# Issuing the loads of the routed rows from ScalarE's queue instead of SyncE's

## The diff under test

The function that issues a load moves from SyncE's program into ScalarE's, with the waits that it had. The first three loads of a stage stand ahead of ScalarE's tile loop. In the loop the load of tile G + 3 stands behind the wait for tile G's up product and ahead of its GELU; in the first half of a stage this goes on into the next half. SyncE is left with the stores and the output.

```diff
         def ffn_act(act, k):
 
+            def load(G):
+                i, p = divmod(G, NPAIR)
+                if p == 0:
+                    act.wait_ge(scat[i % 2], 16 * 2 * HALF * (k + 1))
+                    if i == 2:
+                        act.wait_ge(a["sc_done"], NHP * NBLK)
+                        act.wait_ge(a["q_trig_done"], NHP * NBLK)
+                if G > 2:
+                    act.wait_ge(f["x_tr"], G - 2)
+                rows = d["xs"][i % 2][2 * P * p:2 * P * (p + 1), :]
+                act.dma_start(xs_in[G % 3], rows.rearrange("(s p) f -> p s f", p=P)).then_inc(in_xs[G % 3], 16)
+
             for i in (2 * k, 2 * k + 1):
+                if i % 2 == 0:
+                    if k == 0:
+                        act.wait_ge(w_dn_ready, 1)
+                    for p in range(3):
+                        load(NPAIR * i + p)
                 for p in range(PAIRS_AND_MORE if i % 2 else NPAIR):
                     G = NPAIR * i + p
                     if p < NPAIR:
                         act.wait_ge(f["up_done"], G + 1)
                         if G > 1:
                             act.wait_ge(f["lo_done"], G - 1)
+                        if p + 3 < NPAIR or i % 2 == 0:
+                            load(G + 3)
                         nc.scalar.activation(h32[G % 2], ps_pre[G % 2][:, :, :].rearrange("p c t -> p (c t)"), ACT.Gelu,
                                              scale=s_pre[:, 0:1]).then_inc(f["gelu_done"], 1)
...
             for i in (2 * k, 2 * k + 1):
-                if i % 2 == 0:
-                    if k == 0:
-                        sp.wait_ge(w_dn_ready, 1)
-                    for p in range(3):
-                        load(NPAIR * i + p)
-                for p in range(NPAIR + 3):
-                    if p + 3 < NPAIR:
-                        load(NPAIR * i + p + 3)
-                    elif i % 2 == 0 and p < NPAIR:
-                        load(NPAIR * (i + 1) + p + 3 - NPAIR)
-                    if p >= 3:
-                        store(NPAIR * i + p - 3)
+                for p in range(NPAIR):
+                    store(NPAIR * i + p)
```

More of the change, by code:

```diff
@@ L918, in ffn_sync @@
         def ffn_sync(sp, k):
[L920 to L930, removed]
             def store(G):
```

## The computation

```python
x = x + 0.5 * ffn(layernorm(x))     # feed-forward, k = 0
x = x + attention(layernorm(x))     # 16 heads of 64
x = x + 0.5 * ffn(layernorm(x))     # feed-forward, k = 1

def ffn(x):                         # E = 8 experts, K = 2 per token, I = 512
    weights = softmax(x @ gate_w.T + expert_bias)
    top_w, top_i = top_k(weights, 2)
    sparse_w = one_hot(top_i) * (top_w / (sum(top_w) + 1e-6))   # summed over the two choices
    for e in range(E):
        out += sparse_w[..., e] * (gelu(x @ w_up[e].T) @ w_down[e].T)
    return normalize(out) + x
```

## Where the time went without the edit

| what | value |
|---|---|
| median of three runs | 1272.91 us (1268.85 to 1274.8) |
| the profiled execution, its time | 1271.62 us |
| its span | 1269.8 us |
| mean granted TensorE clock | 0.931 |
| TensorE busy | 927.5 us (73%) |
| VectorE busy | 1009.7 us (80%) |
| ScalarE busy | 708.8 us (56%) |
| GpSimd busy | 766.6 us (60%) |
| loads `arena_b<-xs` issued by SyncE | 92 |
| stores `ys<-arena_b` issued by SyncE | 92 |

### Its profile

The page is one execution under the profiler, slowest core; times in us unless marked ns, Lnnn a source line. Parts: engine busy times, 40 slices in busy tenths (PEclk is TensorE's granted clock), DMA queues, the critical chain, the costliest instruction groups (busy, mean ns, idle before and its releaser), DMA issues.

```text
span 1269.8 us, 32918 instructions
## 1 busy us (share of the span) xinstructions
PE 927.5 (73%) x12872; PEld 749.0 (59%) x12872; DVE 1009.7 (80%) x2109; ACT 708.8 (56%) x1014; POOL 766.6 (60%) x635
## 2 busy tenths in 40 slices
PE   3303989878987878878878887877988878849800
PEld 3303978766665656656656666655756667848700
DVE  7887777977889898898898888899888758538933
ACT  2112757557755755655666675755757646627600
POOL 2178737617767557657656465547887821767264
PEclk9999999989999899999999999998999979969955
DMA  9322424310000000000000000000000012334231
GB/s 339 120 110 79 142 72 120 95 38 6 11 6 8 8 6 8 8 6 8 8 6 2 2 2 2 3 1 14 14 14 14 18 55 70 95 92 123 76 93 52
DMA packets 69508, 61.77 MB, mean 49 GB/s; under 512 B 8304, under 2 KB 60016, under 8 KB 69104
## 3 DMA queue, kind: packets, MB, share of 16 engines
q1 hardware_dynamic: 60448, 42.64, 10.9%
q0 software_dynamic: 8192, 16.79, 4.1%
q10 hardware_dynamic: 720, 0.23, 0.1%
HBM read 30.80 MB, written 28.84 MB: 47 GB/s over the span
## 4 chain that ended last, share of the span: by engine, by line
DVE 25%; PE 24%; POOL 23%; issue 16%; ACT 10%; DMA 2%; DVEq 0%; POOLq 0%; ACTq 0%; SPq 0%
POOL xs L636 8%; POOL arena_a L1376 5%; DVE arena_a L1232 4%; ACT arena_c L1153 3%; PE bank L1043 3%; POOL arena_a L1358 3%; DVE arena_c L828 3%; PE bank L967 3%; DVE xn_new L426 2%; POOL arena_b L665 2%; DVE arena_b L1274 2%; PE bank L969 2%; PE bank L968 2%; POOL arena_c L1380 2%; PE bank L742 2%
## 5 line engine op out<-in xcount | busy, mean ns | idle before, releaser
L636 POOL DMA_INDIRECT xs<-xhl,slot_idx x128 | 154.4, 1206 | 98.2 <-issue 57.2
L803 ACT ACTIVATE arena_c<-bank,s_pre 128x1024 f32<-128x1024 f32 x92 | 102.3, 1112 | 164.4 <-PE bank L744 159.3
L1376 POOL TENSOR_TENSOR arena_a<-arena_a 128x1024 f16<-128x1024 f32 x64 | 139.7, 2183 | 55.3 <-ACT arena_a L1153 54.7
L1358 POOL TENSOR_TENSOR arena_a<-arena_b,trig_rows 128x512 f32<-128x512 f32 x128 | 160.0, 1270 | 8.2 <-issue 8.2
L1153 ACT ACTIVATE arena_c<-arena_a 128x1024 f16<-128x1024 f32 x64 | 67.6, 1057 | 162.4 <-DVE arena_a L1232 162.4
L757 PE MATMUL bank<-wdn_hi,arena_c 128*128 x736 | 131.0, 222 | 31.4 <-DVE arena_c L828 31.4
L665 POOL DMA_INDIRECT arena_b<-ys,slot_idx x96 | 109.0, 1135 | 66.4 <-DMA ys<-arena_b 38.8
L828 DVE SCALAR_TENSOR_TENSOR arena_c<-arena_c,s_h 128x1024 f16<-128x1024 f32 x92 | 124.7, 1355 | 22.2 <-ACT arena_c L808 22.2
L758 PE MATMUL bank<-wdn_hi,arena_c 128*128 x736 | 131.0, 222 | 0.0
L759 PE MATMUL bank<-wdn_lo,arena_c 128*128 x736 | 130.8, 222 | 0.0
L1153 ACT ACTIVATE arena_b<-arena_b 128x512 f16<-128x512 f32 x128 | 80.0, 625 | 62.2 <-DVE arena_b L1257 62.2
(11 more groups left out here) (227 smaller groups left out, 3717.2 us busy)
## 6 DMA issues: line engine op xcount, KB each, us to landing
arena_b<-xs SPq DMA_DIRECT2D x92, 128.0 KB
ys<-arena_b SPq DMA_DIRECT2D x92, 128.0 KB
xs<-arena_c SPq DMA_DIRECT2D x2, 3072.0 KB, 17.7
arena_a<-in_w_up SPq DMA_DIRECT2D x1, 2048.0 KB, 13.3
arena_b<-in_w_down SPq DMA_DIRECT2D x1, 2048.0 KB, 13.6
xs<-xhl,slot_idx POOLq DMA_INDIRECT x128, 2.3
out_x<-x_tok SPq DMA_DIRECT2D x8, 256.0 KB, 2.6
arena_b<-ys,slot_idx POOLq DMA_INDIRECT x96
```

What stands on the lines that cost most here:

```text
L636: nc.gpsimd.indirect_dma_start(d["xs"][half], bass.IndirectOffsetOnAxis(slot_idx[:, half, choice, t:t + 1], axis=0), xhl[:, half, t, :], N ...
L1358: i = nc.gpsimd.tensor_tensor(q_trig[h], q_relu[h], trig_rows[:, bass.ds(u * BLK, BLK)], ALU.mult)
L1376: nc.gpsimd.tensor_tensor(q_lo, arena_a[:, 0:2 * BLK], q_hi, ALU.subtract).then_inc(a["q_lo_done"], 1)
```

## A guess before measuring

The prediction took TensorE to bound the undisturbed feed-forward stretches, with SyncE off the path. Its terms, 1 + 2 + 1 + 3 = 7 us, gave 1280 us; it expected 1279 us, 8 times in 10 between 1272 and 1289.

## On the chip

Change in run time: +1.1%.

The changed kernel takes 1286.58 us (median of nine runs, 1284.0 to 1288.33), the kernel before 1272.04 us (median of ten). The ratio is 1.011, with a 95% interval of 1.0097 to 1.0124: slower by 14.5 us. The profiled execution took 1286.72 us, with a span of 1284.8 us against 1269.8 us; one more execution on record, outside the median, took 1279.77 us.

The account below looks back on a forecast made before the run.

Parts of the forecast that it names:

- Steady tiles: Undisturbed feed-forward tiles: issues fit ScalarE's 0.58 us wait; between nothing and 0.05 us lost each, at most 4, counted 1 us.
- Later loads: Tile 3 of each half: its load waits for the first up product; four starts, 0.5 to 1 us each, counted 2 us.
- The issue in the chain during VectorE's combining: Between tiles with VectorE's combining: ScalarE in the chain once in four tiles, some six times 0.45 us, half counted: 1 us.
- The turn: Third to fourth half: ScalarE waits for the last scatter; last down product 5 us later, warmer TensorE returns 2: loss 3 us.

## Looking back

### Why the prediction was right in direction and too small in size

The prediction was 1279 us, with 1272 to 1289 us as range; measured were 1286.58 us against 1272.04 us. Slower was right, the range held the time, and the loss was half of the measured one: 7 us summed, 14.5 us measured.

**The main cause.** Each load was put between ScalarE's wait for the up product and the GELU, so a GELU started 0.45 us after its up product instead of 0.04 us, and the first of a stage 1.73 us after it. With the same 92 loads on ScalarE but ahead of that wait, the kernel took 1275.3 us, 3.5 us over the kernel before instead of 14.5; with the three loads of the turn to half 3 given back to SyncE as well it took 1272.5 us, ratio 1.0007 (0.9995 to 1.0018). So 11.0 us hang on the position and 2.8 us on the wait for the scatter at the turn, each uncertain by 2 to 3 us. Where in the kernel the 11.0 us arise is shown for a part only.

The sizes below are read from how much later GELUs start than in the kernel before, in one trace each. Traces of kernels that do the same work up to the turn differ in this by up to 3.9 us, so a sum over a long stretch is rough.

**Steady tiles, counted at 1 us: 0.** The GELUs of half 0 keep their period of 2.87 to 2.88 us (141.94, 144.82). ScalarE's slack of 0.58 us took the 0.41 us of wait and issue.

**The table load, not counted: the step that failed.** The prediction priced a stage's start only by its late loads. The table load of the GELU, which had run in idle time (1016.32, for a GELU at 1023.70), fell behind the issue and with it behind the wait for the up product: 1.28 us at 119.05 and again at 1032.63. With the issue it moved the first GELU of each stage by 1.6 and 1.7 us, 3.3 us together. A single GELU of 128 x 1 elements ahead of the wait brought the kernel to 1279.82 us, more than these 3.3 us account for. Of the 7.5 us that the sum lacked, the table load and its issue are the 3.3 us that a row shows; what makes up the rest stands below. The Trainium skill, "ScalarE: Activation LUTs", section "What ACT_TABLE_LOAD costs", gives about 1283 ns for the load, and the trace agrees with 1.28 us. The drain of about 1380 ns that it adds is not seen in the traces, and the measurement decides: the GELU started 0.02 us after the load (120.35 after 119.05 + 1.28).

**Later loads, counted at 2 us: 1.7, but not by lateness alone.** The GELU of tile 3 came 0.4 us later in each of the four halves, and TensorE waited 0.54 us for that load in half 1. With the load issued just behind the start of the GELU it left as late as in the change, 0.04 us after the up product, and TensorE still waited for such loads (0.79 us in half 3), but the kernel took 1276.21 us. The late departure cannot be the main loss.

**The issue in the chain during VectorE's combining, counted at 1 us: 1.8 at most.** The GELUs fell back by another 0.7 us over tiles 3 to 22 of half 3, where three waits of TensorE next to the combining grew by 0.41 us each (2.09 us from 1.68 us, for one); with the load ahead of the wait they did not fall back there. Over the same tiles of half 1 they fell back by 1.1 us, but the waits next to the combining did not grow, and with the load ahead they fell back by 2.6 us: that this part belongs to the issue is not shown.

**The turn, counted at 3 us: 2.8.** ScalarE waited 22.93 us for the scatter ahead of the GELU of tile 20, and three GELUs and splits came behind it. The first transposes of half 3 followed the last scatter by 14.6 us instead of 10.0, where the prediction had 5 us more. Of these 4.6 us, 1.1 came back up to the first GELU, at a granted clock of 1.00 (2.4 GHz) over 1143 to 1147 us instead of 0.50 (1.2 GHz) over 1129 to 1133 us in the kernel before; the prediction had about 2 us for this. Another 0.7 us was gone before, as the last scatter was less late than the GELUs, so the sum came out near in part by luck. With the three loads behind the last GELU instead, still on ScalarE, the transposes followed the first load by 2.2 us, and the kernel took 1277.54 us.

**The rest, not counted: about 5 us.** 3.3 + 1.7 + 1.8 + 2.8 is 9.6 us of the 15.0 us in the traces. The rest lies at the start of half 1 (1.8 us: the first up product ran with matmuls of 0.42 us where the kernel before has 0.28 us, at a granted clock of 0.86 instead of 1.00 over 188 to 200 us), in the last tiles of half 0 (0.7 us) and at both edges of the attention (2.6 us), with some tenths elsewhere. Between its edges the attention stayed 6.8 to 7.3 us late. In two other traces with the same work up to the turn these places came out otherwise: across the attention, up to the first transposes of half 2, the lateness grew by 2.6 us in this trace and fell by 1.5 and by 0.5 us in the others. The clock at the start of half 1 fell to 0.86 to 0.88 in all three, and to 0.86 also in the kernel of 1272.5 us; with the load ahead alone, behind the GELU, or with the table loaded early it stayed at 1.00 in one trace each. So the causes of these 5 us are open. That they follow from the place of the loads and the turn is shown by the times alone, as nothing is left over with both undone.

**The other queue.** The Trainium skill, "DMA: Bandwidth & Descriptors", section "Issuing engines are not separate DMA queues", says that DMAs of different issuers run on the same 16 DMA engines and that only the time to issue is saved. The traces agree in the steady tiles, which take 2.87 to 2.88 us with loads on either issuer. At the turn SyncE had been on the path, which the prediction did not have: its stores waited behind the load for the scatter, VectorE waited 18.61 us for one, and the change took this wait away while it put another on ScalarE. With no GELU and no store behind the scatter wait, the turn was 6.7 us shorter than in the kernel before.

### What to carry to other kernels

A DMA issue with waits of its own, put between an engine's wait and the work that others wait for, delays all that follows it, and a table load too can fall behind the wait: put it ahead of the wait, or right behind the start of an instruction that runs anyway. Here these two places cost 3.5 and 3.8 us where the place between wait and GELU cost 14.5 us. A slack read from steady tiles says nothing about starts and turns; price these from their own rows. And where one load waits for a slow producer, see which finished work stands behind it on the new engine.

### What was not expected of the hardware

An issue of 0.37 us on ScalarE cost 0.41 us when it stood ahead of the GELU (119.17 to 119.58, with the table loaded early) and nothing when it stood behind it: with the GELU running from 118.42 us, and the load behind it, the issue began at 118.43 us, and the next activation started at 119.57 us, on time. The same loads showed a median of 469 ns per issue on SyncE and 366 ns on ScalarE, and that is not the engine: what counts is whether another issue stood right before. On SyncE most loads followed a store by some 0.05 us. Of the issues of loads and stores that stood alone the median was 359 ns on SyncE in the kernel before and 366 ns on ScalarE in the kernel after; of those right behind another it was 470 ns and 492 ns. The 0.45 us that the prediction took came from such a row, an issue of 453 ns that directly followed another.
